# The second of two attentions in a four-layer stack: two query tiles weighed together, and most of the subtractions of the row maxima on GpSimd

**Trace summary.** One profiled execution on the slowest core, in us unless ns is written; L12 is line 12 of the kernel. 1 busy time (PEld: TensorE's weight loads), 2 busy tenths in 40 slices (PEclk: granted clock), 3 DMA queues, 4 the chain that ended last, 5 costly groups with the idle time before them and its releaser, 6 DMA issues. The chain is left out here.

```text
span 3807.9 us, 86135 instructions
## 1 busy us (share of the span) xinstructions
PE 3416.6 (90%) x25890; PEld 2249.6 (59%) x25890; DVE 3019.7 (79%) x6894; ACT 1985.8 (52%) x3832; POOL 1126.8 (30%) x1225
## 2 busy tenths in 40 slices
PE   2698888888896999995999999999999999799998
PEld 1354444545454777773666666666666666577776
DVE  4677777787865999983888888888888887699997
ACT  1355555555553444433666666666666666344443
POOL 4345554545442333322111111111111110233332
PEclk8899999999998999997999999999999999899999
DMA  2233333333321111115333333333333331111111
GB/s 88 79 107 111 105 112 102 113 101 113 98 90 31 50 46 48 49 41 151 71 63 63 63 63 63 66 67 67 64 67 68 66 66 28 39 48 46 50 47 42
DMA packets 278099, 271.00 MB, mean 71 GB/s; under 512 B 30672, under 2 KB 267088, under 8 KB 277840
## 3 DMA queue, kind: packets, MB, share of 16 engines
q1 hardware_dynamic: 277840, 267.58, 27.8%
HBM read 163.65 MB, written 83.89 MB: 65 GB/s over the span
## 5 line engine op out<-in xcount | busy, mean ns | idle before, releaser
L597 DVE CUSTOM_DVE_ANT_0 b_biased<-b_s_ps,b_table 128x512 f32<-128x512 f32 x1024 | 691.5, 683 | 198.5 <-PE b_s_ps L851 188.3
L745 ACT ACTIVATE b_probs<-b_t_ps 128x512 f32<-128x512 f32 x1024 | 611.2, 597 | 427.8 <-PE b_t_ps L861 427.7
L861 PE MATMUL b_t_ps<-b_flip,b_shifted 128*128 128x128 f32 x4096 | 635.8, 279 | 0.7 <-DVE b_shifted L608 0.4
L861 PEld LDWEIGHTS b_t_ps<-b_flip,b_shifted 128*128 128x128 f32 x4096 | 528.1, 144 | 118.0 <-DVE b_shifted L608 13.9
L1435 DVE TENSOR_REDUCE a_top<-a_first_ps 128x1 f32<-128x512 f32 (+3 forms) x768 | 430.5, 591 | 114.9 <-PE a_first_ps L1669 114.0
L851 PE MATMUL b_s_ps<-b_k_stack,b_q_stack 96*128 96x512 bf16 x1024 | 404.8, 396 | 78.2 <-issue 52.8
L1572 ACT ACTIVATE a_probs<-a_second_ps 128x512 f32<-128x512 f32 (+1 forms) x704 | 359.3, 550 | 151.5 <-PE a_second_ps L1694 149.5
L608 DVE TENSOR_SCALAR b_shifted<-b_biased,b_top 128x512 f32<-128x512 f32 x768 | 433.2, 564 | 0.0
L878 PE MATMUL b_o_ps<-b_probs,b_values 128*32 128x128 f32 x8192 | 388.8, 285 | 0.4 <-ACT b_o_sb L751 0.4
L2186 PE MATMUL f_down<-wd_t,f_h_t 128*128 128x256 f32 x1536 | 354.5, 381 | 12.4 <-DVE f_x_out L2047 7.4
L1667 PE MATMUL a_first_ps<-a_k_stack,a_q_stack 96*128 96x512 bf16 (+3 forms) x1024 | 290.9, 314 | 73.1 <-DVE a_top L1435 69.7
(11 more groups left out here) (180 smaller groups left out, 5869.0 us busy)
## 6 DMA issues: line engine op xcount, KB each, us to landing
qk_parts<-a_parts SPq DMA_DIRECT2D x64, 384.0 KB, 2.5
a_q_stack<-qk_parts SPq DMA_DIRECT2D x384, 64.0 KB, 2.3
a_k_stack<-qk_parts SPq DMA_DIRECT2D x384, 64.0 KB, 2.3
qk_parts<-b_parts SPq DMA_DIRECT2D x64, 384.0 KB, 2.5
b_q_stack<-qk_parts SPq DMA_DIRECT2D x192, 128.0 KB, 4.4
b_k_stack<-qk_parts SPq DMA_DIRECT2D x192, 128.0 KB, 4.6
a_swapped<-a_plain SPq DMA_DIRECT2D x128, 128.0 KB, 2.1
a_x_in<-in_x SPq DMA_DIRECT2D x16, 512.0 KB, 4.6
```

Source lines behind the costliest of these rows:

```text
L597: dve.tensor_tensor_reduce(out=biased[:, n % RING, 0:keys], in0=s_ps[n % RING][:, 0:keys], in1=table[:, 0 if rotary else head, first:first ...
L745: act.activation(probs[:, u % 2, m % G, 0:keys // P, :], t_ps[m % 2][:, 0:keys].rearrange("p (k q) -> p k q", q=P), ACT.Exp, scale=-1.0 if ...
L861: ins = pe.transpose(t_ps[m % 2][:, k * P:(k + 1) * P], shifted[:, m % RING, k * P:(k + 1) * P], (ident if rotary else flip)[:, :])
```

**Old kernel.**

| what | value |
|---|---|
| median of three runs | 3813.48 us |
| profiled execution | 3809.57 us, span 3807.9 us |
| busy share of the span | PE 90%, DVE 79%, ACT 52%, POOL 30% |
| attention B, score matmul | x1024, 404.8 us busy, 396 ns each |
| attention B, four turns a step | x4096, 635.8 us busy, 279 ns each |
| attention B, weights times values | x8192, 388.8 us busy, 285 ns each |
| attention B, bias and maximum (DVE) | x1024, 691.5 us busy, 683 ns each |
| attention B, exponential (ACT) | x1024, 611.2 us busy, 597 ns each |

**Computes.**

```python
def _L0_attn_b_ref(queries, Wq, bq, Wk, bk, Wv, bv, Wo, bo, pos_bias):   # 16 heads of 16
    q = queries @ Wq.T + bq
    k = queries @ Wk.T + bk
    v = queries @ Wv.T + bv
    ...
    idx = jnp.arange(L1)[:, None] - jnp.arange(L2)[None, :] + (L2 - 1)
    attn_mask = pos_bias[:, idx]
    scores = jnp.einsum('bhqd,bhkd->bhqk', q, k) * scale + attn_mask[None]
    attn = jax.nn.softmax(scores, axis=-1)
    heads = jnp.einsum('bhqk,bhkd->bhqd', attn, v)
    out = heads.transpose(0, 2, 1, 3).reshape(Bq, L1, D)
    return out @ Wo.T + bo
...
x = x + _L0_attn_a_ref(_layernorm(x, axis=-1), ...)
x = x + _L0_ffn_ref(_layernorm(x, axis=-1), ...)
x = x + _L0_attn_b_ref(_layernorm(x, axis=-1), ...)
x = x + _L0_ffn_ref(_layernorm(x, axis=-1), ...)
```

**Modification.** Attention B gets a function of its own. Two query tiles of four heads are now weighed together (matmuls of 256 query columns, for eight steps at a time); their outputs for all four query tiles are copied, turned and normalised at once, after 16 steps instead of after four. The maximum is subtracted in place in a ring of five buffers, by VectorE for every fourth step and by GpSimd for the other three; ScalarE subtracts none. The values of the next sequence are projected ahead, and GpSimd copies them into place four heads at a time. The order of the small jobs between the steps is new, and for the first sequence all projections run ahead of the first step. Matmul, exponential and bias passes of a step keep their shapes otherwise.

```diff
+STEPS = (H // G) * NT * G
+UNIT = 2 * G
+UNITS = STEPS // UNIT
+BRING, SRING, TRING = 5, 4, 2
+TURN_LAG = 4
...
+F_WEIGH_AT = (14, 14, 18, 18)
+F_COPY_AT, F_TURN_AT, F_UNIT_AT = 27, 29, 30
+F_USES = (("item", 3, 65), ("turn", None, 13), ("z", 0, 15), ("z", 1, 17), ("item", 0, 21), ("heads", 0, 25),
+          ("heads", 1, 27), ("turn", None, 29), ("out", 0, 33), ("out", 1, 37), ("item", 1, 41), ("turn", None, 45),
+          ("v", 0, 49), ("v", 1, 53), ("item", 2, 57), ("turn", None, 61))
+F_USE_AT = {(kind, n): s for kind, n, s in F_USES if kind != "turn"}
+F_STATS_AT, F_SCALE_AT, F_APPLY_AT = 5, 9, 10
...
+def ring_slot(n):
+    return n % STEPS % BRING
+def ring_back(n):
+    return next(d for d in range(1, 2 * BRING) if ring_slot(n - d) == ring_slot(n))
+def vector_shifts(n):
+    return n % STEPS % 4 == 3
+def full_attention(nc, name, x_src, x_dst, scratch, ident, w, vecs, tables):
...
-def attention(nc, name, rotary, x_src, x_dst, scratch, ident, w, vecs, tables, ffn_weights=None):
+def full_attention(nc, name, x_src, x_dst, scratch, ident, w, vecs, tables):
...
-        biased = sb("biased", [P, RING, L])
-        top = sb("top", [P, RING])
-        shifted = sb("shifted", [P, RING, L])
-        probs = sb("probs", [P, 2, G, NT, P])
+        biased, top = sb("biased", [P, BRING, L]), sb("top", [P, BRING])
+        probs = sb("probs", [P, 2, NT, G, 2 * P])
+        o_sb = sb("o_sb", [P, L])
+        denom = sb("denom", [P, NT, G])
...
+        s_ps = [ps(f"s_ps{i}", [P, L]) for i in range(SRING)]
+        t_ps = [ps(f"t_ps{i}", [P, L]) for i in range(TRING)]
+        o_ps, misc = ps("o_ps", [P, L]), ps("misc", [P, L])
...
+            def shift(b, n):
+                if vector_shifts(n):
+                    return
+                pool.wait_ge(biased_done, at(b, STEPS, n + 1))
+                pool.sem_inc(pool_gate, 1)
+                pool.tensor_scalar(biased[:, ring_slot(n), :], biased[:, ring_slot(n), :], top[:, ring_slot(n):ring_slot(n) + 1],
+                                   None, ALU.subtract).then_inc(shifted, 1)
+            def place_values(b, g):
+                pool.wait_ge(v_ready, at(b, 2, 2))
+                since(pool, pv_done, at(b, UNITS, 2 * g + 2 - UNITS))
+                pool.sem_inc(pool_gate, 1)
+                pool.tensor_copy(values[:, :, g * G:(g + 1) * G, 0:DH], next_values[:, :, g * G:(g + 1) * G, :])\
+                    .then_inc(placed, 1)
...
+                since(dve, turned, at(b, STEPS, n - ring_back(n) + 1))
...
             def shift(b, n):
 
-                m = n % STEPS
-                keys = width(m // G)
-                since(dve, turned, at(b, STEPS, n - RING + 1))
+                if not vector_shifts(n):
+                    return
                 dve.wait_ge(biased_done, at(b, STEPS, n + 1))
-                dve.tensor_scalar(shifted[:, m % RING, 0:keys], biased[:, m % RING, 0:keys],
-                                  top[:, m % RING:m % RING + 1], None, ALU.subtract).then_inc(dve_shifted, 1)
+                dve.sem_inc(gate, 1)
+                dve.tensor_scalar(biased[:, ring_slot(n), :], biased[:, ring_slot(n), :], top[:, ring_slot(n):ring_slot(n) + 1],
+                                  None, ALU.subtract).then_inc(dve_shifted, 1)
...
+            def normalise(b, g):
+                turned_o = misc[:, :].rearrange("p (t j d) -> p t j d", t=NT, j=G)
+                columns = slice(g % NG * G * DH, (g % NG + 1) * G * DH)
+                if g % NG == 0:
+                    since(dve, ht_done, at(b, DT, 0))
+                dve.wait_ge(o_turned, at(b, NG, g + 1))
+                dve.reciprocal(denom[:, :, :], turned_o[:, :, :, DH]).then_inc(denom_done, 1)
+                dve.wait_ge(denom_done, at(b, NG, g + 1))
+                dve.tensor_tensor(heads_out[:, :, columns].rearrange("p t (j d) -> p t j d", j=G),
+                                  turned_o[:, :, :, 0:DH],
+                                  denom[:, :, :].unsqueeze(3).to_broadcast([P, NT, G, DH]), ALU.mult)\
                     .then_inc(unit_done, 1)
...
-            def shift(b, n):
-                m = n % STEPS
-                keys = width(m // G)
-                since(act, turned, at(b, STEPS, n - RING + 1))
-                act.wait_ge(biased_done, at(b, STEPS, n + 1))
-                act.activation(shifted[:, m % RING, 0:keys], biased[:, m % RING, 0:keys], ACT.Identity,
-                               scale=-1.0, bias=top[:, m % RING:m % RING + 1]).then_inc(act_shifted, 1)
...
             def exps(b, n):
 
-                m = n % STEPS
-                u = m // G
-                keys = width(u)
-                if m % G == 0:
-                    since(act, pv_done, at(b, UNITS, n // G - 1))
+                u, half = n // UNIT, tile_of(n) % 2
+                if n % UNIT == 0:
+                    since(act, pv_done, at(b, UNITS, u - 1))
                 act.wait_ge(turned, at(b, STEPS, n + 1))
-                act.activation(probs[:, u % 2, m % G, 0:keys // P, :],
-                               t_ps[m % 2][:, 0:keys].rearrange("p (k q) -> p k q", q=P),
-                               ACT.Exp, scale=-1.0 if on_act(m) else 1.0).then_inc(probs_ready, 1)
+                act.activation(probs[:, u % 2, :, n % G, half * P:(half + 1) * P],
+                               t_ps[n % TRING][:, :].rearrange("p (k q) -> p k q", q=P), ACT.Exp)\
+                    .then_inc(probs_ready, 1)
...
+            def copy_o(b, g):
+                since(act, o_turned, at(b, NG, g))
+                act.wait_ge(pv_done, at(b, UNITS, 2 * g + 2))
+                act.activation(o_sb[:, :], o_ps[:, :], ACT.Copy).then_inc(o_copied, 1)
...
             def turn(b, n):
 
-                m = n % STEPS
+                since(pe, probs_ready, at(b, STEPS, n - TRING + 1))
+                if vector_shifts(n):
+                    pe.wait_ge(dve_shifted, at(b, STEPS // 4, n // 4 + 1))
+                else:
+                    pe.wait_ge(shifted, at(b, STEPS * 3 // 4, n - (n + 1) // 4 + 1))
+                for k in range(NT):
+                    ins = pe.transpose(t_ps[n % TRING][:, k * P:(k + 1) * P],
+                                       biased[:, ring_slot(n), k * P:(k + 1) * P], flip[:, :])
...
-                if k < tiles:
-                    for j in range(G):
-                        ins = pe.matmul(o_ps[VW * j:VW * (j + 1), 0:P], values[:, k, (u // NT) * G + j, :],
-                                        probs[:, u % 2, j, k, :], start=(k == 0), stop=(k == tiles - 1),
-                                        tile_position=(0, VW * j))
-                    if k == tiles - 1:
-                        ins.then_inc(pv_done, 1)
...
+            def weigh(b, u, k):
+                g, half = u // 2, u % 2
                 if k == 0:
+                    if half == 0:
+                        since(pe, o_copied, at(b, NG, g))
+                        pe.wait_ge(placed, at(b, NG, g + 1))
+                    pe.wait_ge(probs_ready, at(b, STEPS, (u + 1) * UNIT))
+                for j in range(G):
+                    ins = pe.matmul(o_ps[VW * j:VW * (j + 1), half * 2 * P:(half + 1) * 2 * P],
+                                    values[:, k, g % NG * G + j, :], probs[:, u % 2, k, j, :],
+                                    start=(k == 0), stop=(k == NT - 1), tile_position=(0, VW * j))
+                if k == NT - 1:
+                    ins.then_inc(pv_done, 1)
...
+            def turn_o(b, g):
+                pe.wait_ge(o_copied, at(b, NG, g + 1))
+                for t in range(NT):
+                    ins = pe.transpose(misc[:, t * P:(t + 1) * P], o_sb[:, t * P:(t + 1) * P], ident[:, :])
+                ins.then_inc(o_turned, 1)
...
+            turn_z(0, 0)
+            misc_empty(0, "z", 0)
+            turn_z(0, 1)
             for i in range(2):
-                since(pe, item_copied, i)
+                if i:
+                    misc_empty(0, "item", i - 1)
                 project(0, i)
-            pe.wait_ge(item_copied, 2)
+            for k in range(2):
+                misc_empty(0, *(("v", 0) if k else ("item", 1)))
+                project_v(0, k)
+            for i in range(2, NI):
+                misc_empty(0, *(("item", 2) if i > 2 else ("v", 1)))
+                project(0, i)
...
+                for s in range(kind.slots):
                     if kind.runs(s):
                         score(b, s)
-                    if kind.runs(s - LAG):
-                        turn(b, s - LAG)
-                    n = s - O_FIRST
+                    if kind.runs(s - TURN_LAG):
+                        turn(b, s - TURN_LAG)
                     for k in range(NT):
-                        if n % G == WEIGH_STEP[k] and kind.runs(n):
-                            weigh(b, n // G, k)
+                        u = kind.every(s, F_WEIGH_AT[k], UNIT)
+                        if u is not None:
+                            weigh(b, u, k)
...
```

(238 more changed lines are left out.)

401 lines of the change are left out of this document (96 added, 305 removed).

**After the run.** The kernel now needs 1.5% more time.

The changed kernel takes 3871.11 us (median of four runs, 3865.49 to 3874.22) against 3813.07 us before in the same comparison: a ratio of 1.0151, 95% interval 1.0134 to 1.0169. It is slower by 58 us, and outside the range of the forecast. The profiled execution has a span of 3872.2 us, 64.3 us longer than that of before (3807.9).

A forecast was written before the change was run, and what follows sets the result against it. TensorE was taken to bound attention B; savings of 64 + 23 - 10 = 77 us gave 3736 us, and the prediction was 3738 us, range 3690 to 3800.

The forecast's parts named there:

- TensorE sets the pace: Attention B, 2200 to 2600 us: TensorE busy 379.63 of 400 us, VectorE 325.36; TensorE was to keep pacing after the change.
- GpSimd's price: Attention B: 48 GpSimd subtractions a sequence at 671 ns, 32 us; with old work about 48 of some 87 us.
- The rival that was named, 3850 us: GpSimd subtractions at 1277 ns or more, with contention, pace attention B at about 94 us a sequence; slower: 11%.
- TensorE's savings, 77 us in the sum: TensorE in attention B: 64 us plus 23 us saved, less 10 us lost, makes 77 us.
- the longer matmuls with the values: Weights times values in attention B: 8192 short matmuls become 4096 of 256 columns, 390 us become 326, saving 64 us.
- the turns of the outputs: Attention B: 256 output turns, four in a row overlapping, save 0.18 us each, 46 us, half counted: 23 us.
- start and end: Attention B: projections before the first step, some 8 us, and a slightly later drain of the last sequence; 10 us lost.
- The first sequence projects everything before its first step: Start of attention B: all projections run ahead of the first sequence's first step, costing some 8 us.

**Why the prediction was wrong.**

The forecast was 3738 us, faster than the 3813 us of before; the changed kernel takes 3871 us. The main cause is the price of one GpSimd instruction. The subtraction of a row's maximum from a 128x512 float32 tile, written as a tensor-scalar instruction, takes 1582 ns on GpSimd on average, and 48 of them in each of 16 sequences fill the engine: it is busy 389.45 of 400 us in the middle of attention B, while TensorE, which paced this part before, waits for it. With only the form of the instruction changed, to a two-input subtraction with the maximum broadcast along the row, it takes 1040 ns (median) and the kernel 3727 us, 2.1% faster than before. A second, smaller cost is a late transfer in the first sequence, 21 us in the traces.

Step by step:

- **TensorE sets the pace.** True of the kernel before (379.63 of 400 us busy). That it would stay so hung on GpSimd's price. After the change the period of a sequence is GpSimd's. In the 400 us from 2200 us it runs 207 subtractions, 4.31 sequences of 48, so a sequence takes 92.8 us. GpSimd's share of that is 325.0 us / 4.31 = 75.4 us of subtractions, 64.5 us / 4.31 = 15.0 us of other work and 2.4 us of idle time. The kernel before did 277 steps in the same stretch, 92.4 us a sequence; over all of attention B it took 90.7.
- **GpSimd's price: the step that failed.** The forecast took 671 ns, the price of a one-input select of the same size, and so 32 us of subtractions a sequence where they take 75. That the select reads one tensor, as this subtraction does, was no ground to take its price: on this engine forms of one and the same size differ by a factor of more than two. Measured with VectorE idle, four each, 128x512 float32: row scalar 1568 ns, constant scalar 1487, two full tiles 1262, broadcast maximum 1038, copy 612. The Trainium skill, GPSIMD Engine Reference, section 4.1 Engine selection, says that one-input elementwise work on GpSimd runs at roughly line rate and two-input work about twice slower than on VectorE; by that rule the one-input form would be the cheap one. The copy, 612 ns, agrees; for the subtraction these runs show the opposite order, and the measurement decides.
- **The rival that was named, 3850 us.** It had GpSimd pacing at 94 us a sequence, close to the 92.8 measured, but by another way: 1277 ns for each subtraction makes 77 us a sequence, and contention, unpriced, was to add the other 17. There is little contention in the price. Alone the instruction takes 1568 ns, in the pipeline 1552 at least and 1562 in the median; with VectorE subtracting for every second step the median is 1620. VectorE loses more: its subtraction takes 643 ns on average here, the longest 999, where with GpSimd only 16% busy, before the change, it took 571. That lengthening is not new, and GpSimd need not subtract to cause it: before, one pass of VectorE took 1.94 us, begun 0.71 us behind the start of a GpSimd pass of 2.36 us over 128x1024 elements. The Trainium skill, SBUF — State Buffer, section Who interferes with whom, says that VectorE's tensor-scalar passes and GpSimd can take one shared pair of ports in turns, whoever starts first holding it for the whole instruction. The lengthened passes of VectorE agree with that; that the ports are the cause is not shown by these runs. VectorE's bias pass, with one input in PSUM, stayed between 666 and 694 ns.
- **TensorE's savings, 77 us in the sum: borne out once GpSimd does not pace, in part by errors that cancel.** With the subtractions off GpSimd altogether, on VectorE and ScalarE, the kernel took 3747 us against 3810; with VectorE doing every second one, 3731 us; with the two-input form, 3727 us. That is 63, 79 and 82 us saved. The sum was 64 us for the longer matmuls with the values, 23 for the turns of the outputs, less 10 for start and end. By the busy time of their groups the 256-column matmuls cost 67.0 ns each, not the 79.7 taken from attention A, so 4096 of them are 274 us in place of 390, 116 us less. But groups overlap with their neighbours, so this is not what the engine got back. All of TensorE's busy time, from the end of the feed-forward layer to the last score, is 1402.5 us before (9.8 ahead of the first score, 1392.7 behind it) and 1294.1 with the two-input form (17.6 and 1276.5): 108 us less, where 64 + 23 = 87 were counted. Against it, TensorE stands idle 30 us more between the first and the last score (87.9 against 58.3), 24.6 us of it in one stall that the forecast did not have.
- **The first sequence projects everything before its first step, put at some 8 us.** The place was right, the cause and the size were not. The first score starts 44.4 us after the feed-forward layer's last matmuls end (1731.7 and 1776.1 us on the trace); in the kernel before it was 47.1 us (1725.4 and 1772.5), so the first score is not delayed by the projections. But the input of the second sequence is now asked for behind the bias tables and the last stacks, at 1802.2 us (before the change at 1763.0), and VectorE waits 26.5 us for it in step 5 counted from 0, with the other engines behind it. Asked for at 1768.0 us, the same kernel takes 3850 us: 21.0 us less from first to last score in the traces, 17 to 21 us less by the times.

The sum that holds: attention B from first to last score grew by 56.4 us. 21.0 us of that are the stall of the first sequence, and the other 35.4 us are GpSimd pacing the sixteen sequences at about 92.9 us (1486.0 / 16), where before they took 90.7 (1450.6 / 16) and where the same arrangement with the cheaper instruction takes 85.2 us (1364.0 / 16), the stall still in it. A start 3.6 us later and a drain 4.0 us longer complete the 64 us between the two profiled spans. With the instruction at 1040 ns, still dearer than the 671 assumed, the kernel takes 3727 us, inside the range of 3690 to 3800: the step on GpSimd's price is the one that turned the sign.

What stays open: why a tensor-scalar subtraction costs 1.5 times the two-input one with the broadcast maximum on this engine, and 1.2 times the one with a full tile. The runs show the price and that it belongs to the form, not what makes it. Nor is it shown why the 256-column matmuls are cheaper here than in attention A. The cheaper instruction and the earlier transfer were not run together.

**What to carry to other kernels.**

Before work moves to GpSimd, take the price of that very form of instruction, and if no row has it, measure four of them in a corner of the kernel; an instruction of the same size and number of inputs is no substitute. When an engine nears 90% of the period with the price that the rival takes, the forecast rests on that price and its chances should say so. When a pipeline's prologue is reordered, look at where each next input is asked for in its queue, and which in-order engine meets it first: here one transfer asked for late held up VectorE for 26.5 us and cost the kernel about 20.

**What the runs showed of the hardware.**

- On GpSimd a 128x512 float32 subtraction costs 1568 ns with a row scalar, 1487 ns with a constant, 1262 ns with a full second tile, and 1038 ns with a second input broadcast along the row; a copy 612 ns, VectorE idle in all.
- The same subtraction on VectorE takes 479 ns in the median with GpSimd 16% busy and 550 with it 97% busy. Single ones take longer, up to 1358 ns where the two engines subtract for every second step each, and 1941 ns beside a GpSimd pass over 128x1024 elements. GpSimd's longest was 1845 ns against 1553 at least.
- Float32 matmuls of 128 rows to 32 columns, four side by side in the array, take 67.0 ns of busy time each for 256 columns when sixteen follow each other, against 47.6 ns for 128 columns in groups of eight and sixteen. This is for each matmul of the trace; one call in the program leaves two.
